# A token encoder as one pipeline over groups and layers, features on partitions, with its closing norm and input product

### Which function is being tuned?

```python
h = E[x] + sinusoidal_pe(L, D)[None, :, :]
for _ in range(N):                      # N = 4 layers, one set of weights
    q, k, v = h @ Wq + bq, h @ Wk + bk, h @ Wv + bv      # 16 wide
    s = jnp.einsum('bqd,bkd->bqk', q, k) * scale
    a = jax.nn.softmax(s, axis=1)
    o = jnp.einsum('bqk,bkd->bqd', a, v)
    attn = jnp.tile(o, (1, 1, H)) @ Wo + bo              # H = 8
    h1 = layer_norm(attn + h, ln_g, ln_b)
    ff = (h1 @ W1 + b1) @ W2 + b2                        # no nonlinearity between
    h = layer_norm(h1 + ff, ln_g, ln_b)
# then, at the head of the delta-rule block:
out = _layernorm(h) @ ip_w.T + ip_b
```

### Which lines change?

The token stage and the input stage become one stage, `token_stage(nc, io, m, weights)`, and `attention_input_stage` goes. In the new stage an item is one group in one layer. A step `u` works on up to six items, each in another phase: item `u` gets queries, keys and scores, item `u-1` its exponentials and values, item `u-2` its attended values, `u-3` its first norm, `u-4` the feed-forward product and the second variance, `u-5` the end of the second norm. A layer takes six steps (`PERIOD`), four of them start an item; four groups then pass an ending of three steps. The order in each engine's stream is written out by hand and unrolled.

The state stays with features on partitions throughout. Subtracting the mean is put into weights: `centre` is the identity less 1/128, applied to the residual as one product of 512 columns; Wo and `wff` lose their means over the output features beforehand, and Wv, Wo and their biases are multiplied into one 128x128 matrix `wvo` and rows `bvo`. The variance is a product of a constant matrix `average` with the squares. The root is taken by ScalarE as exp(-0.5 ln(var + eps)) on 512 columns for all partitions. Queries and keys are one product (keys in rows 32 to 47). The bias vectors become per-partition scalars. The weighted values are 128 features wide and accumulate on the centred residual.

The embedding gathers count on one semaphore for each group. The delta-rule weights are loaded by SP before the zero fills of the expert buffers. In the LSTM layers SPLIT goes from 256 to 320.

```diff
-def token_stage(nc, io, m):
+def token_stage(nc, io, m, weights):
...
+    PERIOD = 6
+    STEPS = PERIOD * LAYERS + GROUPS + 2
...
+            layer, g = u // PERIOD, u % PERIOD
+            return (layer, g) if u >= 0 and g < GROUPS and layer < LAYERS else None
...
+                sp.dma_start(ipw[:, :], io["L0_attn_ip_w"]).then_inc(s["ip_in"], 16)
+                sp.dma_start(ipb[:, :], io["L0_attn_ip_b"]).then_inc(s["ip_in"], 16)
+                load_attention(sp, io, weights)
...
+                    nc.gpsimd.tensor_tensor(v[:, g], v[:, g], rz[:, g, :].unsqueeze(2).to_broadcast([P, GS, D]), ALU.mult).then_inc(s["vn_done"], 1)
...
+                        in_offset=bass.IndirectOffsetOnAxis(ap=idx[:, b:b + 1].bitcast(U32), axis=0)).then_inc(m.embedded[b // GS], 16)
...
+                for u in range(STEPS):
+                    scaled_values(item(u - 1))
...
+                        last = nc.scalar.activation(es[:, g, j, :], B4[g][:, j, :], ACT.Exp, bias=nmx[:, g, j:j + 1], accum_out=zs[:, g, j:j + 1])
...
+                    nc.scalar.activation(sq[:, g, :], B[g], ACT.Square, bias=c1[:, 0:1]).then_inc(s["sq1_done"], 1)
...
+                    nc.scalar.activation(logv[:, g, :], A[g], ACT.Ln, bias=eps[:, 0:1]).then_inc(s["ln1_done"], 1)
...
+                    nc.scalar.activation(rstd[:, g, :], logv[:, g, :], ACT.Exp, scale=-0.5).then_inc(s["rstd1_done"], 1)
...
+                nc.scalar.preload_act_table_set("natural_log_exp_and_others")
...
+                for u in range(STEPS):
+                    root2(item(u - 5))
+                    squares3(ending(u))
+                    squares2(item(u - 4))
+                    root1(item(u - 3))
+                    exponentials(item(u - 1))
+                    root3(ending(u - 1))
+                    squares1(item(u - 2))
...
-                                normalise_stats(nc, dve, Y4[g], stats[:, g], mom[:, g], var[:, g, :], s,
...
+                    nc.vector.tensor_scalar(kT[:, g, :], A[g][32:48, :], bqk[32:48, 0:1], None, ALU.add).then_inc(s["k_done"], 1)
...
+                    nc.vector.tensor_scalar(qT[:, g, :], A[g][0:DH, :], bqk[0:DH, 0:1], 0.25, ALU.add, ALU.mult).then_inc(s["q_done"], 1)
...
+                    nc.vector.tensor_reduce(out=nmx[:, g, :], in_=B4[g], axis=AX.X, op=ALU.max, negate=True).then_inc(s["mx_done"], 1)
...
+                    nc.vector.tensor_tensor(v[:, g], A4[g], bvo[:, :].unsqueeze(1).to_broadcast([P, GS, D]), ALU.add).then_inc(s["ve_done"], 1)
...
+                    nc.vector.reciprocal(rz[:, g, :], zs[:, g, :]).then_inc(s["rz_done"], 1)
...
+                    nc.vector.scalar_tensor_tensor(out=xn[:, g, :], in0=B[g], scalar=c1[:, 0:1], in1=rstd[:, g, :], op0=ALU.add,
+                                                   op1=ALU.mult).then_inc(s["x1_done"], 1)
...
+                    nc.vector.tensor_scalar(hT[:, g, :], xn[:, g, :], lngb[:, 0:1], lngb[:, 1:2], ALU.mult, ALU.add).then_inc(s["h_done"], 1)
...
+                    nc.vector.tensor_tensor(hT[:, g, :].rearrange("p (j c) -> p j c", j=GS), A4[g], peT[:, :].unsqueeze(1).to_broadcast([P, GS, P]),
+                                            ALU.add).then_inc(s["h_done"], 1)
...
+                    nc.vector.tensor_tensor(xn[:, g, :], A[g], rstd[:, g, :], ALU.mult).then_inc(s["x3_done"], 1)
...
+                nc.vector.tensor_scalar(centre[:, :], m.ident, -1.0 / D, None, ALU.add).then_inc(s["scaled"], 1)
...
+                nc.vector.tensor_scalar(wo[:, :], wo[:, :], wo_mean[:, 0:1], None, ALU.subtract).then_inc(s["centred_wo"], 1)
...
+                nc.vector.tensor_scalar(wff[:, :], wff_c[:, :], lngb[:, 0:1], None, ALU.mult)
...
+                embedded(0)
+                for u in range(STEPS):
+                    keys(item(u))
+                    normal2(item(u - 5))
+                    queries(item(u))
+                    hidden(item(u - 5))
+                    normal1(item(u - 3))
+                    values(item(u - 1))
+                    embedded(u + 1)
+                    inverse_sums(item(u - 1))
+                    rows_out(ending(u))
+                    maxima(item(u))
+                    normal3(ending(u - 1))
...
+                    residual(ending(u - 2))
...
-                            last = nc.tensor.matmul(Y4[g][:, j, :], hT[:, g, j * P:(j + 1) * P], ident, start=False, stop=True)
...
-                                    nc.tensor.matmul(Y4[g][:, j, :], m.ones_row[0:1, 0:P], cff[:, 0:D], start=True, stop=False)
...
+                        last = nc.tensor.transpose(A4[g][:, j, :], emb[:, GS * g + j, :], m.ident)
...
+                    nc.tensor.matmul(A[g][0:48, :], wqk[:, :], hT[:, g, :], start=True, stop=True).then_inc(s["qk_mm"], 1)
...
+                        last = nc.tensor.matmul(B4[g][:, j, :], kT[:, g, j * P:(j + 1) * P], qT[:, g, j * P:(j + 1) * P], start=True, stop=True)
...
+                        last = nc.tensor.matmul(A4[g][:, j, :], hT[:, g, j * P:(j + 1) * P], wvo[:, :], start=True, stop=True)
...
+                    nc.tensor.matmul(B[g], centre[:, :], hT[:, g, :], start=True, stop=False, skip_group_check=True)
...
+                        last = nc.tensor.matmul(B4[g][:, j, :], v[:, g, j, :], es[:, g, j, :], start=False, stop=(j == GS - 1), skip_group_check=True)
...
+                    nc.tensor.matmul(A[g], average[:, :], sq[:, g, :], start=True, stop=True).then_inc(s["var1_mm"], 1)
...
+                    nc.tensor.matmul(B[g], wff[:, :], xn[:, g, :], start=True, stop=True).then_inc(s["ff_mm"], 1)
...
+                    nc.tensor.matmul(A[g], average[:, :], sq[:, g, :], start=True, stop=True).then_inc(s["var2_mm"], 1)
...
+                    nc.tensor.matmul(A[g], centre[:, :], hT[:, g, :], start=True, stop=True)
...
+                        last = nc.tensor.transpose(B4[g][:, j, :], hT[:, g, j * P:(j + 1) * P], m.ident)
...
+                    nc.tensor.matmul(B[g], average[:, :], sq[:, g, :], start=True, stop=True).then_inc(s["var3_mm"], 1)
...
+                        last = nc.tensor.matmul(A4[g][:, j, :], xn[:, g, j * P:(j + 1) * P], ipw[:, :], start=True, stop=True)
...
+                    nc.tensor.matmul(ff_ps, w1T[:, c, :], w2[:, c, :], start=(c == 0), stop=False)
...
+                    nc.tensor.matmul(col_ps[:, 1:2], w2[:, c, :], b1[:, c:c + 1], start=(c == 0), stop=False)
...
+                for u in range(STEPS):
+                    end_rows(ending(u))
+                    queries_keys(item(u))
+                    feed_forward(item(u - 4))
+                    variance1(item(u - 3))
+                    values(item(u - 1))
+                    embedding(u + 1)
+                    variance3(ending(u - 1))
+                    attended(item(u - 2))
...
+                    input_product(ending(u - 2))
+                    variance2(item(u - 4))
+                    scores(item(u))
...
-def attention_input_stage(nc, io, m, weights):
...
-                load_attention(sp, io, weights)
...
-def attention_stage(nc, io, m):
+def token_attention_stage(nc, io, m):
...
-    SPLIT = GT - (256 if lstm else 192)
+    SPLIT = GT - 192
...
-        for stage in (token_stage, attention_stage, mixture1_stage, recurrent_stage, mixture2_stage):
+        for stage in (token_attention_stage, mixture1_stage, recurrent_stage, mixture2_stage):
```

More of the change, by code:

```diff
@@ L155, in token_stage, with item, ending @@
+        def item(u):
+            layer, g = u // PERIOD, u % PERIOD
+            return (layer, g) if u >= 0 and g < GROUPS and layer < LAYERS else None
+        def ending(u):
+            g = u - PERIOD * LAYERS
+            return g if 0 <= g < GROUPS else None
         with nc.Block() as block:
@@ new lines, in exponentials, with squares1 @@
+                def exponentials(it):
+                    if it is None:
+                        return
+                    n, g = GROUPS * it[0] + it[1] + 1, it[1]
+                    act.wait_ge(s["mx_done"], n)
+                    for j in range(GS):
+                        last = nc.scalar.activation(es[:, g, j, :], B4[g][:, j, :], ACT.Exp, bias=nmx[:, g, j:j + 1], accum_out=zs[:, g, j:j + 1])
+                    last.then_inc(s["exp_done"], 1)
+                def squares1(it):
+                    if it is None:
+                        return
+                    n, g = GROUPS * it[0] + it[1] + 1, it[1]
+                    act.wait_ge(s["x_mm"], n)
+                    nc.scalar.activation(sq[:, g, :], B[g], ACT.Square, bias=c1[:, 0:1]).then_inc(s["sq1_done"], 1)
@@ new lines, in squares2, with root2 @@
+                def squares2(it):
+                    if it is None:
+                        return
+                    n, g = GROUPS * it[0] + it[1] + 1, it[1]
+                    act.wait_ge(s["ff_mm"], n)
+                    nc.scalar.activation(sq[:, g, :], B[g], ACT.Square, bias=c2[:, 0:1]).then_inc(s["sq2_done"], 1)
+                def root2(it):
+                    if it is None:
+                        return
```

(30 more changed lines are left out.)

466 lines of the change are left out of this document (237 added, 229 removed).

### What did one profiled run look like?

The page is one execution under the profiler, slowest core; times in us unless marked ns, Lnnn a source line. Parts: engine busy times, 40 slices in busy tenths (PEclk is TensorE's granted clock), DMA queues, the critical chain, the costliest instruction groups (busy, mean ns, idle before and its releaser), DMA issues. The chain is left out here.

```text
span 2731.2 us, 41623 instructions
## 1 busy us (share of the span) xinstructions
PE 2162.6 (79%) x14854; PEld 1444.8 (53%) x14854; DVE 1484.7 (54%) x3188; ACT 985.8 (36%) x2290; POOL 1180.4 (43%) x1121
## 2 busy tenths in 40 slices
PE   6999977899999767497665777689986899864692
PEld 4666644677778655397321223255552555543351
DVE  2433348755655023121368986878868788633352
ACT  2212212344444321043256664745446454300110
POOL 3111012744445501300406996179971899613104
PEclk7565558999999875599777999789997899955896
DMA  5000011111111100184002221022210222100562
GB/s 210 0 0 0 0 41 20 42 25 33 33 33 33 38 5 12 44 228 136 25 15 53 83 77 43 2 74 73 72 39 2 71 72 70 40 7 18 151 195 75
DMA packets 195919, 149.62 MB, mean 55 GB/s; under 512 B 93287, under 2 KB 155059, under 8 KB 194210
## 3 DMA queue, kind: packets, MB, share of 16 engines
q1 hardware_dynamic: 191138, 138.49, 18.1%
q0 software_dynamic: 4608, 8.86, 1.1%
HBM read 108.68 MB, written 39.19 MB: 54 GB/s over the span
## 5 line engine op out<-in xcount | busy, mean ns | idle before, releaser
L1567 DVE TENSOR_TENSOR_SCAN mc_states<-psum,mc_dbu 128x512 f32<-128x512 f32 x384 | 459.4, 1217 | 47.8 <-issue 30.1
L1477 POOL TENSOR_TENSOR mc_hc<-mc_states,mc_c_sb 128x1024 f32<-128x1024 f32 x192 | 451.7, 2352 | 45.0 <-DVE mc_states L1567 37.6
L1605 PE MATMUL psum<-mc_hc,ident 128*128 128x512 f32 x768 | 414.5, 636 | 52.4 <-POOL mc_hc L1477 52.4
L1488 ACT ACTIVATE psum<-dt,a 128x508 f32<-128x508 f32 x384 | 261.7, 687 | 20.1 <-DVE mc_states L1567 19.2
L1467 POOL TENSOR_TENSOR mc_dbu<-dtu,mc_b_sb 128x512 f32<-128x512 f32 (+1 forms) x192 | 227.1, 1184 | 13.0 <-ACT mc_b_sb L1495 13.0
L636 POOL TENSOR_TENSOR fw_tmp<-zeros 128x30 f32<-128x30 f32 (+14 forms) x240 | 121.4, 506 | 255.0 <-DMA zeros<-fw_blocks 236.9
L1605 PEld LDWEIGHTS psum<-mc_hc,ident 128*128 128x128 f32 x768 | 123.5, 192 | 117.7 <-POOL mc_hc L1477 75.3
L189 POOL TENSOR_TENSOR t_rstd<-t_var,neg_half 128x4 f32<-128x4 f32 x32 | 32.3, 1009 | 291.7 <-DVE t_var L51 291.7
L640 POOL TENSOR_TENSOR zeros<-zeros,fw_tmp 128x30 f32<-128x30 f32 (+14 forms) x240 | 133.3, 556 | 18.8
L1553 DVE TENSOR_TENSOR mc_dbu<-psum,dtu 128x512 f32<-128x512 f32 (+1 forms) x192 | 136.7, 712 | 7.3 <-PE psum L1582 7.0
L1495 ACT ACTIVATE mc_b_sb<-psum 128x256 f32<-128x256 f32 (+1 forms) x192 | 70.1, 365 | 171.5 <-PE psum L1588 170.6
(11 more groups left out here) (394 smaller groups left out, 4724.5 us busy)
## 6 DMA issues: line engine op xcount, KB each, us to landing
mc_c_sb<-c_rows SPq DMA_DIRECT2D x192, 256.0 KB, 3.2
e_w<-in_L_ffn_ew SPq DMA_DIRECT2D x64, 256.0 KB, 3.1
slots_x<-zeros SPq DMA_DIRECT2D x12, 1024.0 KB, 12.6
e_x<-slots_x SPq DMA_DIRECT2D x96, 128.0 KB, 2.3
slots_y<-e_y SPq DMA_DIRECT2D x96, 128.0 KB, 1.9
e_w<-in_L_ffn_w SPq DMA_DIRECT2D x64, 128.0 KB, 2.3
fw_blocks<-fw_A SPq DMA_DIRECT2D x128, 32.0 KB, 1.7
zeros<-fw_blocks SPq DMA_DIRECT2D x8, 512.0 KB, 3.7
```

The source lines that it names most:

```text
L1477: nc.gpsimd.tensor_tensor(hc[:, k % 2], states[:, k % 2], c_sb[:, k % AHEAD, :].unsqueeze(1).to_broadcast([P, HALVES, GT]), ALU.mult).then ...
L1488: nc.scalar.activation(decay4[:, f, :, 1:P], z["dt"][:, f, cols].rearrange("p (b t) -> p b t", b=GS)[:, :, 1:P], ACT.Exp, scale=z["a"][:, ...
L1567: nc.vector.tensor_tensor_scan(out=states[:, k % 2, f, :], data0=decay_ps[:, f, :], data1=dbu[:, k % 2, f, :], initial=0.0, op0=ALU.mult, ...
L1605: last = nc.tensor.matmul(y_ps[:, f, :], m.ident, hc[:, k % 2, f, :], start=False, stop=(n == NSTATE - 1), skip_group_check=True)
```

### What were the times without the change?

| what | us |
|---|---|
| median of 3 executions | 2707.17 (2706.18 to 2713.07) |
| the profiled execution, whole | 2733.23 |
| its span, first to last instruction | 2731.2 |
| mean granted TensorE clock in it | 0.816 |
| TensorE busy by its records | 2162.6 |
| VectorE busy | 1484.7 |
| GpSimd busy | 1180.4 |
| ScalarE busy | 985.8 |

### What was expected?

TensorE was taken to bound the front, which goes to 23 + 135 + 11 + 4.8 = 174 us against 398.4 (-225); with SPLIT's -12, 2707 - 237 = 2470, placed at 2472 us, range 2450 to 2545.

### Faster or slower?

Faster: a run takes 9.1% less time than it did.

The changed kernel takes 2462.8 us (median of four runs, 2457.5 to 2469.0), the kernel before 2706.7 us beside it: a ratio of 0.9095, 95% interval 0.9065 to 0.9125, or 245 us less (237 to 253). Forecast were 2472 us, in a range of 2450 to 2545, with a sum that saves 237.

What follows compares the result with a forecast made beforehand.

Steps and rivals of the forecast that it cites:

- TensorE's work: New front: 7.35 us of products per item, 16 items 118 us, 135 us with last rows and embedding transposes.
- The clock: New front's loop: TensorE at full clock, since only scores stay narrow, with 2 us for a start at the lower level.
- The clock rival: New front's loop stays at a clock of 0.60: 90 us more, 2562 us; chance 0.10.
- The other engines: New front, per item: ScalarE 5.5 us, VectorE 4.9, GpSimd's product 1.28; none but TensorE is the bound.
- chain-bound rival: New front: hops between engines cost 0.3 us more per link, steps last 6.5 instead of 4.9, 2510 us; chance 0.12.
- Waits: New front: 11 us of added TensorE waits, 5 of them at 0.3 us per item; bounds 3 and 40.
- cold start: Start of the new front: 2 us at the lower clock level, counted among the waits.
- The tail: End of the new front: the chain of the last rows leaves about 3 us of TensorE idle.
- Setup, start, border: New front: first loop product at about 23 us against 34.12, not waiting for all gathers; stage border 4.8 us, neutral.
- Tables: Rival in the new front: Square outside the table set, some 70 loads, 90 us on ScalarE, 2523 us; chance 0.04.
- SPLIT: LSTM scan: GpSimd's turn falls to 3.25 us, TensorE's stays 3.33 and is late next; -12 us, bounds +5 and -22.
- Slower: Rival in the new front: one item at a time, 24.5 us each, clock falls, 2742 us; chance 0.02.

Runs made afterwards that it cites:

- e6_full_rows: The changed kernel with eight more products of 128 rows (identity times zeros, 128 columns) per item: 2493.7 us.
- e5_one_row: The changed kernel with eight more one-row products per item that add nothing, ahead of each values and attended product: 2617.9 us.
- e7_two_logs: The changed kernel with each of the two logarithms per item made twice: 2472.7 us.
- e11_all_gathers: The changed kernel with the first embedding's transposes waiting for all sixteen gathers instead of the first four: 2476.6 us.
- e4_set_not_named: The changed kernel without the line that names ScalarE's table set by hand for the token stage: 2530.1 us.
- e2_split_alone: The kernel before with SPLIT at GT - 192 in all layers, on the old front: 2690.2 us against 2702.6, ratio 0.9953.
- e9: The kernel before with the one-row bias products of L329 made 128 rows high: 2648.6 us against 2706.3.

### Why was the prediction right?

Point by point, by its own steps:

- *TensorE's work.* An item was to take 7.35 us and 0.3 of waits; 30.49 / 4 = 7.62. TensorE's records leave no gap in a layer, so the 0.3 is not seen as waiting but as wider spacing of some products (0.99 us behind the joint product at 84.07, where 0.9 had been taken). The row at 197.74 in the earlier trace rows, read as L294's, is L295's, of the same shape. e6_full_rows confirms the price of a product used there: 8 x 0.22 x 16 = 28 against 28.4 measured.
- *The clock.* 1.00 in the loop, as taken from the earlier trace rows against the earlier trace rows. The reason given, narrow operands, holds in a sharper form: what costs is a narrow product in turn with a full one, first by its own doubled spacing, then by the level. The score products, 16 rows, come eight records in a row and stay in the new loop without harm. The clock rival was a real price: in e5_one_row, whose loop has more work, the lower level costs some 80 us at a clock of 0.74, where 90 had been worked out for 0.60.
- *The other engines.* In 30 us of a layer ScalarE had 20.8 us and VectorE 19.0; 5.5 and 4.9 us per item had been taken, 5.2 and 4.8 came. GpSimd's product took 1.04 us instead of 1.28; it bounds nothing. e7_two_logs takes away the chain-bound rival.
- *Waits.* 11 us had been taken, and as a whole they fit; the parts don't. The cold start cost more than the 2 us taken: the products from 21.18 to 31.53 us are at the pace of the lower level or close to it, and at the later pace they would take 4.9 us and 0.65 of waiting, so it cost about 4.8. (The first layer, 32.40 us against 30.49, shows only part of this, since some of its steps lack the later phases.) The tail left TensorE idle for 1.0 us (0.41 + 0.59) of the 3. The layers show TensorE without a gap. That these cancel is luck.
- *Setup, start, border.* First product at 21.2 instead of 23; border 4.55 against 4.8. That the earlier start comes from the gathers, the prediction's reason, holds for 7.3 of 12.9 us (e11_all_gathers); the rest is the smaller preparation ahead of the loop. That the moved attention loads cost nothing was not tried by itself; no wait of the front names them.
- *Tables.* One load, as forecast; the rival's price, 2523 us, came out at 2530 in e4_set_not_named, though there the loads stand at logarithm and exponential. The rival's own reason, Square outside the set, falls by the one load of the changed kernel.
- *SPLIT.* The -12 is right (12.3 in the traces, 12.7 in e2_split_alone), and its working is not. The turn fell all the way to 3.32 us, where TensorE's floor had been put at 3.33; that gave 23 us, the far bound of 22. The 10.7 that are missing went back at the chunk borders, of which the prediction said only that they gain nothing. Two errors cancelled; the number is luck. Which engine sets the 3.32 us isn't shown. The idle time on GpSimd that was to show the prediction right is nearly absent between borders: in 1571 to 1594 us TensorE's records cover all of 23 us, VectorE and GpSimd are busy for 22.91 of them, and in the layer without the LSTM GpSimd's two products alone take 3.27 us a turn.
- *Slower.* One item at a time was not run; nothing in the trace resembles it.

The sum was to be 174 us for the front; it is 169.2 (21.2 to the loop's first product, 143.4 to the end of the last copy, 4.55 for the border), and this is half of the 9 us by which the median lies under 2472; the other half is less than the spread of the runs (2457 to 2469). The 2496 us for a profiled execution did not come: it took 2469.0, since the 21 us at L2077 belonged to one execution and had nothing to do with the change.

What stays open: why border turns of 5.6 us occur in the LSTM layers with SPLIT at 256 and in none of the runs with 320 and the old finish. TensorE's wait for `y` is shorter there (1.54 us against 1.84), and yet it falls to the lower level. In the layer without the LSTM, where SPLIT is 320 before and after, both lengths occur (5.1 and 6.8 us). Open too is what each part of the new front is worth beyond what e5, e9 and e11 single out.

### What carries over to other kernels?

Price a one-row product by its neighbours, not by its columns: put in turn with full products it nearly doubled the spacing of both here, and enough of them brought TensorE to its lower level, which record cover doesn't show; a bias belongs into the next engine's instruction, or into a product of full height. When the bound engine of a loop is relieved, look at the loop's own borders, since the lag that it used to work off there turns into waiting, and an engine that waits at a border can come out of it at the lower level. Where exponential and logarithm alternate, name the table set and count the loads in the trace.

### What did the hardware show that was not expected?

- A stretch can be covered by TensorE's records 30 of 30 us at a granted clock of 0.50 or at 1.00, with 70 or 156 records in it (e5_one_row, e6_full_rows). The Trainium skill's "TensorE: Matmul & The Clock Gate", Part 1, says that activity releases the throttle; taking the cover of the records for activity, these rows disagree.
- The clock column can miss the lower level: it reads 1.00 for 0 to 24 us of the changed kernel, where eight records of L502 take 2.07 us and the first two records of L422 1.94, the pace of the lower level. With 20 unused products ahead the same eight take 1.16 us, and the column reads 0.78. The durations are the safer reading.
- Four one-row products per item cost 49 us, eight 155: the price is not proportional, since the clock stays near 1.00 with the first, but for the first layer (0.72), and falls to between 0.50 and 0.87 with the second.
